# Scores two pairs ahead, unpadded queries, projections moved into other stages, and a compact inverse in all five layer norms

### What does this kernel compute?

```python
def _layernorm(x, axis=-1, eps=1e-05):
    m = jnp.mean(x, axis=axis, keepdims=True)
    v = jnp.var(x, axis=axis, keepdims=True)
    return (x - m) / jnp.sqrt(v + eps)

# _L0_attn_ref: a gated scan
    params = jnp.einsum('btc,dc->btd', x, W) + b
    gates, values = jnp.split(params, 2, axis=-1)
    gates = jax.nn.sigmoid(gates)
    values = jnp.tanh(values)
    _, hidden = jax.lax.associative_scan(_scan_op, (gates, values), axis=1)

# _L0_xattn_ref: causal cross-attention, 16 heads of 16 channels
    qp = q @ Wq.T
    kv = latent_kv @ Wkv_expand.T
    ...
    scores = jnp.einsum('bhqd,bhkd->bhqk', qh, kh) * inv_sqrt_d
    scores = jnp.where(causal, scores, jnp.finfo(scores.dtype).min)
    attn = jax.nn.softmax(scores, axis=-1)
    out = jnp.einsum('bhqk,bhkd->bhqd', attn, vh)
    return out @ Wout.T

    x = x + _L0_attn_ref(_layernorm(x), ...)
    x = x + _L0_xattn_ref(_layernorm(x), ctx_512, ...)
    x = x + _L0_ffn_ref(_layernorm(x), ...)      # router and experts
    x = x + _L1_attn_ref(_layernorm(x), ...)     # state space
    x = x + _L1_xattn_ref(_layernorm(x), ctx_512, ...)
    x = x + _L1_ffn_ref(_layernorm(x), ...)
```

### What was edited?

All five norms: the variance is written as four strips of 112 columns on four groups of 32 partitions, the square root and the reciprocal work on 128 x 112, and four small matmuls against `pick` spread the inverse over all partitions into PSUM, from where DVE multiplies. ACT calls a square root on one column ahead of each norm, and a sigmoid ahead of the first activation. The input is loaded in two halves. In the first sub-layer the second half uses the other four banks. The key projection goes from ahead of the first sub-layer into the second norm, the value projection from the second norm into the first pairs of the cross-attention. Queries are packed without padding (the keys carry the zeros), so their projection has two chunks. The scores are made two pairs ahead, the output projection is split in two halves, and the router's mixing weights move from behind the cross-attention to ahead of it. In the fourth norm's users, `ssm_dt(1)` goes before `ssm_bc(0)`.

```diff
+        def ln_var_pe(pe, k, hf):
+            pe.wait_ge(s_sq, 2 * k + hf + 1)
+            for c in range(KC):
+                for g in range(4):
+                    mm = pe.matmul(PS[32 * g:32 * g + 32, 2 + hf, 0:NQ], avg[:, 0:32], sq[:, hf, c, NQ * g:NQ * g + NQ],
+                                   start=c == 0, stop=c == KC - 1)
+            mm.then_inc(s_var, 1)
+
+        def ln_spread_pe(pe, k, hf):
+            pe.wait_ge(s_cen, 4 * k + 3 + hf)
+            for g in range(4):
+                rows = slice(32 * g, 32 * g + 32)
+                mm = pe.matmul(PS[:, 4 * (1 - hf) + g, 0:NQ], pick[rows, :], std[rows, hf, :], start=True, stop=True)
+            mm.then_inc(s_var, 1)
...
             for hf in range(2):
-                v.wait_ge(s_cen, 2 * k + hf + 1)
-                v.wait_ge(s_std, 2 * k + hf + 1)
-                own.step(v.reciprocal(stds[hf], stds[hf]))
-                v.tensor_tensor(both(xn, hf), both(xn, hf), cols(stds[hf]).unsqueeze(1).broadcast_to((P, KC, HB, T)),
-                                ALU.mult).then_inc(s_xn, 1)
+                v.wait_ge(s_std, 2 * k + hf + 1)
+                v.reciprocal(std[:, hf, :], std[:, hf, :]).then_inc(s_cen, 1)
+            for hf in range(2):
+                v.wait_ge(s_cen, 4 * k + hf + 1)
+                v.wait_ge(s_var, 4 * k + 3 + hf)
                 for c in range(KC):
+                    xc = half(xn, c, hf).rearrange("p (g b) t -> p g b t", g=4)
+                    r = PS[:, 4 * (1 - hf):4 * (1 - hf) + 4, 0:NQ].rearrange("p g (b t) -> p g b t", t=T)
+                    ins = v.tensor_tensor(xc, xc, r, ALU.mult)
+                ins.then_inc(s_xn, 1)
...
+            ln_mean_pe(pe, 1, 0)
+            pe.wait_ge(s_w2, 16 * 7)
+            cross_keys((0, 1))
+            ln_mean_pe(pe, 1, 1)
+            cross_keys((2, 3, 4))
+            ln_var_pe(pe, 1, 0)
+            cross_keys((5,))
+            ln_var_pe(pe, 1, 1)
+            cross_keys((6, 7))
+            pe.wait_ge(x_kc, 8)
+            for hf in range(2):
+                ln_spread_pe(pe, 1, hf)
...
+                for m in range(KC):
+                    for c in range(KC):
+                        mm = pe.matmul(bank(4 * (1 - hf) + m), wxq[:, c, m * P:(m + 1) * P], half(xn, c, hf), start=c == 0, stop=c == KC - 1)
+                    mm.then_inc(x_qm, 1)
...
-            for i in range(PAIRS):
-                if i + 1 < PAIRS:
-                    cross_scores(i + 1)
-                if i >= 1:
-                    cross_channels(i - 1)
-                cross_turn(i)
-                cross_values(i)
-            cross_channels(PAIRS - 1)
...
+            cross_scores(0)
+            cross_values_of_keys(0)
+            cross_values_of_keys(1)
+            cross_scores(1)
+            cross_turn(0)
+            cross_values_of_keys(2)
+            cross_values_of_keys(3)
+            cross_scores(2)
+            cross_values(0)
+            for i in range(1, PAIRS):
+                cross_turn(i)
+                cross_channels(i - 1)
+                if i + 2 < PAIRS:
+                    cross_scores(i + 2)
+                cross_values(i)
+            cross_out(0)
+            cross_channels(PAIRS - 1)
+            cross_out(1)
             ln_pe(pe, 2)
```

More of the change, by code:

```diff
@@ L24 @@
 BT = B * T
+NQ = NT // 4
 C = 256
@@ L94, in decoder @@
         sq = sb("sq", [P, 2, KC, NT])
-        std = sb("std", [P, NT])
-        stds = (std[:], sq[:, 0, 0, :])
+        std = sb("std", [P, 2, NQ])
+        pick = sb("pick", [P, P])
+        warm = sb("warm", [P, 6])
         avg = sb("avg", [P, P])
@@ L128, in decoder @@
         hid = sb("hid", [P, KC, NT], where=p2)
-        wxq = sb("wxq", [P, KC, XH * XDP], where=p2)
+        wxq = sb("wxq", [P, KC, C], where=p2)
         wxk = sb("wxk", [64, XH * XDP], where=p2)
@@ L264, in decoder @@
         p6.close()
-        s_x = sem("x_loaded")
+        s_x = [sem(f"x_loaded_{n}") for n in range(2)]
         s_w1 = sem("w1_loaded")
@@ L270, in decoder @@
         s_mean = sem("ln_mean")
-        s_cen = sem("ln_centred")
+        s_cen = sem("ln_centred_and_inverted")
         s_sq = sem("ln_squared")
-        s_var = sem("ln_var")
+        s_var = sem("ln_var_and_spread")
         s_std = sem("ln_std")
@@ L329, in _ @@
         def _(sp):
-            sp.dma_start(xT[:], A["xT"].rearrange("(c p) b t -> p c b t", p=P)).then_inc(s_x, 16)
+            for hf in range(2):
+                halves = slice(HB * hf, HB * hf + HB)
+                sp.dma_start(xT[:, :, halves, :], A["xT"][:, halves, :].rearrange("(c p) b t -> p c b t", p=P)).then_inc(s_x[hf], 16)
             sp.dma_start(w0[:], A["W0"].rearrange("(c p) n -> p c n", p=P)).then_inc(s_w1, 16)
@@ L435, in _ @@
             sp.wait_ge(s_out, 16 * B)
-        def ln_mean_pe(pe, k):
-            for hf in range(2):
[L440 to L445, removed]
-            for hf in range(2):
[L447 to L450, removed]
@@ L452, in ln_pe, with mean_bank, ln_mean_pe @@
-        def ln_pe(pe, k):
-            ln_mean_pe(pe, k)
-            ln_var_pe(pe, k)
+        def mean_bank(k, hf):
+            return bank(4 * (k == 1) + hf)
+        def ln_mean_pe(pe, k, hf):
+            pe.wait_ge(s_xr, 2 * k + hf + 1)
+            for c in range(KC):
+                mm = pe.matmul(mean_bank(k, hf), avg[:], half(xT, c, hf), start=c == 0, stop=c == KC - 1)
+            mm.then_inc(s_mean, 1)
+        def ln_var_pe(pe, k, hf):
[5 more added lines that the diff above has]
+            mm.then_inc(s_var, 1)
@@ new lines, in ln_spread_pe, with ln_pe @@
+        def ln_spread_pe(pe, k, hf):
[4 more added lines that the diff above has]
+            mm.then_inc(s_var, 1)
+        def ln_pe(pe, k):
+            for hf in range(2):
+                ln_mean_pe(pe, k, hf)
+            for hf in range(2):
+                ln_var_pe(pe, k, hf)
+            for hf in range(2):
+                ln_spread_pe(pe, k, hf)
@@ L456, in both, with ln_warm_act, ln_square_act, ln_std_act @@
         def both(t, hf):
             return t[:, :, HB * hf:HB * hf + HB, 0:T]
-        def ln_square_act(act, k):
+        def ln_warm_act(act, k):
+            act.activation(warm[:, k:k + 1], epsc[:], ACT.Sqrt)
+        def ln_square_act(act, k, hf):
+            act.wait_ge(s_cen, 4 * k + hf + 1)
+            act.activation(sq[:, hf, :, :].rearrange("p c (b t) -> p c b t", t=T), both(xn, hf), ACT.Square).then_inc(s_sq, 1)
+        def ln_std_act(act, k, hf):
+            act.wait_ge(s_var, 4 * k + hf + 1)
+            act.activation(std[:, hf, :], PS[:, 2 + hf, 0:NQ], ACT.Sqrt, bias=epsc[:]).then_inc(s_std, 1)
@@ L461, in ln_square_act, with ln_act @@
+        def ln_act(act, k):
+            ln_warm_act(act, k)
             for hf in range(2):
-                act.wait_ge(s_cen, 2 * k + hf + 1)
-                act.activation(sq[:, hf, :, :].rearrange("p c (b t) -> p c b t", t=T), both(xn, hf), ACT.Square).then_inc(s_sq, 1)
-        def ln_std_act(act, k):
+                ln_square_act(act, k, hf)
             for hf in range(2):
-                act.wait_ge(s_var, 2 * k + hf + 1)
-                act.activation(stds[hf], PS[:, 2 + hf, 0:NT], ACT.Sqrt, bias=epsc[:]).then_inc(s_std, 1)
@@ L470, in ln_act @@
-        def ln_act(act, k):
-            ln_square_act(act, k)
-            ln_std_act(act, k)
+                ln_std_act(act, k, hf)
         def ln_dve(v, own, k):
@@ L476, in ln_dve @@
                 v.wait_ge(s_mean, 2 * k + hf + 1)
[L477 removed]
+                v.tensor_tensor(both(xn, hf), both(xT, hf), mean_bank(k, hf).unsqueeze(1).broadcast_to((P, KC, HB, T)),
                                 ALU.subtract).then_inc(s_cen, 1)
             for hf in range(2):
[L480 removed]
                 v.wait_ge(s_std, 2 * k + hf + 1)
[L482 to L484 removed]
+                v.reciprocal(std[:, hf, :], std[:, hf, :]).then_inc(s_cen, 1)
+            for hf in range(2):
+                v.wait_ge(s_cen, 4 * k + hf + 1)
+                v.wait_ge(s_var, 4 * k + 3 + hf)
+                for c in range(KC):
+                    xc = half(xn, c, hf).rearrange("p (g b) t -> p g b t", g=4)
+                    r = PS[:, 4 * (1 - hf):4 * (1 - hf) + 4, 0:NQ].rearrange("p g (b t) -> p g b t", t=T)
+                    ins = v.tensor_tensor(xc, xc, r, ALU.mult)
+                ins.then_inc(s_xn, 1)
             v.wait_ge(s_xn, 2 * k + 2)
@@ L492, in _ @@
             g.memset(xn[:], 0.0).then_inc(s_const, 1)
+            own.step(g.memset(pick[:], 0.0))
+            for r in range(3):
+                own.step(g.memset(pick[32 * r:32 * r + 1, :], 1.0))
+            g.memset(pick[96:97, :], 1.0).then_inc(s_const, 1)
+            g.wait_ge(s_const, 4)
             own.step(g.memset(ident[:], 0.0))
@@ L634, in _ @@
         def _(pe):
[L635 to L644, removed]
+            pe.wait_ge(s_const, 1)
+            for hf in range(2):
+                ln_mean_pe(pe, 0, hf)
+            for hf in range(2):
+                ln_var_pe(pe, 0, hf)
```

(147 more changed lines are left out.)

4 lines of the change are left out of this document (2 added, 2 removed).

### Where does the old version spend its time?

The page is one execution under the profiler, slowest core; times in us unless marked ns, Lnnn a source line. Parts: engine busy times, 40 slices in busy tenths (PEclk is TensorE's granted clock), DMA queues, the critical chain, the costliest instruction groups (busy, mean ns, idle before and its releaser), DMA issues.

```text
span 1313.5 us, 18948 instructions
## 1 busy us (share of the span) xinstructions
PE 1107.3 (84%) x7248; PEld 620.8 (47%) x7248; DVE 889.3 (68%) x1242; ACT 580.8 (44%) x825; POOL 687.3 (52%) x407
## 2 busy tenths in 40 slices
PE   7877789778377777757999979999999999999881
PEld 3466445333377767753444424444444444444341
DVE  3443654364899999964556675777777777776347
ACT  4322311155688888721233235444455444445310
POOL 2000000201789898811466527888888888887600
PEclk9865889889555555558999978999999999999995
DMA  8000000030344545302111101000000000000000
GB/s 261 0 3 2 0 0 1 0 79 5 99 139 116 141 116 140 88 1 75 50 49 56 54 4 31 16 17 16 16 16 32 16 16 16 16 4 4 9 4 29
DMA packets 34822, 57.05 MB, mean 43 GB/s; under 512 B 10378, under 2 KB 22314, under 8 KB 34740
## 3 DMA queue, kind: packets, MB, share of 16 engines
q1 hardware_dynamic: 34740, 55.93, 14.9%
HBM read 52.67 MB, written 1.38 MB: 41 GB/s over the span
## 4 chain that ended last, share of the span: by engine, by line
PE 48%; issue 23%; DVE 21%; POOL 5%; ACT 2%; DMA 1%; SPq 0%; DVEq 0%; POOLq 0%; ACTq 0%
PE PS L1047 10%; PE PS L1013 6%; PE PS L1030 5%; PE PS L1036 5%; PE PS L952 4%; PE PS L961 4%; PE PS L1058 3%; DVE dec L1626 2%; DVE cn L1758 2%; PE PS L972 2%; PE PS L1064 2%; DVE mt L1635 2%; DVE rt L1614 2%; DVE rt L1617 2%; DVE rmp L1734 1%
## 5 line engine op out<-in xcount | busy, mean ns | idle before, releaser
L1734 DVE TENSOR_REDUCE rmp<-PS 128x1 f32<-128x500 f32 x336 | 211.2, 675 | 99.4 <-PE PS L1013 99.1
L1404 ACT ACTIVATE pe<-PS 125x896 f32<-125x896 f32 x192 | 172.2, 916 | 217.1 <-PE PS L1036 213.6
L592 POOL TENSOR_TENSOR psm<-psm,pe 125x896 f32<-125x896 f32 x96 | 199.9, 2082 | 38.3 <-ACT pe L1404 33.3
L1047 PE MATMUL PS<-pe,kvr 125*64 125x448 f32 x768 | 165.3, 552 | 0.0
L588 POOL TENSOR_TENSOR psm<-pe 125x896 f32<-125x896 f32 x48 | 105.1, 2189 | 55.4 <-ACT pe L1404 30.0
L514 POOL MEMSET dtc<- 64x1024 f32 x1 | 0.9, 944 | 233.2 <-DVE xT L1558 233.2
L891 PE MATMUL PS<-rc,rb 64*64 64x56 f32 x2048 | 63.1, 312 | 68.8 <-POOL rc L532 68.8
L1013 PE MATMUL PS<-khi,qa 128*128 128x500 f16 x336 | 111.4, 390 | 5.3 <-DVE rmp L1734 2.4
L903 PE MATMUL PS<-uh,mt 128*128 128x32 f32 x512 | 115.6, 402 | 0.0
L903 PEld LDWEIGHTS PS<-uh,mt 128*128 128x128 f32 x512 | 111.5, 330 | 3.2
L615 POOL TENSOR_TENSOR cn<-cn 96x448 f32<-96x448 f32 x64 | 70.3, 1127 | 76.5 <-PE PS L972 56.2
(11 more groups left out here) (290 smaller groups left out, 2001.7 us busy)
## 6 DMA issues: line engine op xcount, KB each, us to landing
frac<-time_scratch SPq DMA_DIRECT2D x64, 224.0 KB, 4.2
ab<-decay_scratch SPq DMA_DIRECT2D x64, 224.0 KB, 3.7
kvx<-in_ctx_dram SPq DMA_DIRECT2D x16, 375.0 KB
lwq<-in_Lwq_dram SPq DMA_DIRECT2D x16, 128.0 KB, 2.1
lwo<-in_Lwo_dram SPq DMA_DIRECT2D x16, 128.0 KB, 2.1
qb<-qa SPq DMA_DIRECT2D x16, 112.0 KB, 2.3
lwc<-in_Lwc_dram SPq DMA_DIRECT2D x16, 96.0 KB, 1.9
xT<-in_xT_dram SPq DMA_DIRECT2D x1, 1024.0 KB, 5.2
```

The source lines that it names most:

```text
L592: g.tensor_tensor(psm[:, k, :, :], psm[:, k, :, :], tile[nth], ALU.add).then_inc(c_pa, 1)
L1047: mm = pe.matmul(PS[DC * hf:DC * hf + DC, 4, 0:NT], kvr[:, b % 3, j, :], pe3[:, j % TILES, hf, :], start=j == 0, stop=j == KT - 1)
L1404: act.activation(pe3[:, j % TILES, :, :], PS[0:KP, 2 * (j % 2):2 * (j % 2) + 2, 0:NT], ACT.Exp).then_inc(c_ex, 1)
L1734: v.tensor_reduce(rmp[:, n // QB, n % QB:n % QB + 1], PS[:, (6 if b == 0 else 5) + n % 2, 0:S // 3], AX, ALU.max).then_inc(c_mr, 1)
```

### How fast was the old version?

| what | value |
|---|---|
| median of 3 runs | 1315.14 us (1311.89 to 1315.83) |
| the profiled execution | 1315.32 us, span 1313.5 us |
| busy in that span | PE 1107.3 us (84%), DVE 889.3 us (68%), POOL 687.3 us (52%), ACT 580.8 us (44%) |
| granted PE clock, first eight of 40 slices, in tenths | 9 8 6 5 8 8 9 8 |

### Faster or slower?

Run time went down by 3.0%.

The changed kernel takes 1277.68 us (median of 4 runs, 1269.42 to 1278.88) against 1315.49 us: 37.8 us less, a ratio of 0.9698 with a 95% interval from 0.9648 to 0.9749. A second set of four runs, taken later, gave 1280.65 us (1275.19 to 1285.22) against 1315.32 us, 0.9748 (0.9714 to 0.9783). The profiled execution took 1278.75 us, span 1277.0 us.

The account below looks back on a forecast made before the run. Up to the cross-attention's end at 134.3 us it took one chain over PE, DVE and ACT to set the time. Savings of 11 + 12 + 8 + 11 = 42 us gave 1273 us, between 1259 and 1289 us.

Parts of the forecast that it names:

- Three later norms: The three norms after the second: shorter reciprocals, second half ready 3.5 to 4 us sooner in each, about 11 us saved.
- Start and first sub-layer: Kernel start: shorter reciprocals, halved input, parameters not behind key copies; first scan near 19 us, 11 us saved.
- Second norm and queries: Second norm: inverse saves 4 us; query projection: last copy loses about 8 us against the norm's end; 12 us in all.
- The pair loop and its ends: Cross-attention pairs: scores two ahead fill PE's 8.8 us wait; with earlier output half and moved mixing weights 8 us saved.
- The rest of the kernel: The kernel outside the four counted savings: should keep its pace.
- The way to end slower: First sub-layer and after loop: denser start lowers clock to 5 or 6 tenths, costing some 50 us, 1323 us; slower 0.03.

### Why was the prediction right in its total, and where its steps missed?

Measured were 1277.7 and, in a second set, 1280.7 us, against 1273 us forecast and a range from 1259 to 1289 us; the forecast saving of 42 us was 37.8 and 34.7 us.

That the total came so close is in part luck: its terms missed by +6.4 us (later norms), -5.2 us (first sub-layer), -2.1 us (queries) and -2.7 us (loop), and of the stages forecast to keep their pace some gave back 5.2 us and others gained 3.2 us.

The main cause of the outcome, about half of it, is the shorter norms. Reading DVE's timelines, the five norms went from 72.8 to 42.2 us, 30.5 us less, and with their arithmetic put back as before, their early table calls (a square root or a sigmoid on one column, ahead of need) taken out, and all else of the change kept, the kernel took 1299.3 us: 18.7 to 21.6 us of the gain are gone, 14.6 us remain against the kernel before. The rest is the rearrangement of the first two sub-layers. In the profile of that kernel 6.1 us of the loss lie in the state space, which the norms do not touch, and its loop ran 2.6 us faster than in the changed kernel, so read by stages the norms' share is 17 to 19 us: about 13 us for the compact inverse, less what the stages behind it hand back, and about 6 us for the early calls. This rests on one profile of each kernel, at clocks that differ, and is good to a few microseconds only.

- *Three later norms, forecast to save 11 us by shorter reciprocals.* The mechanism held, the size was too small: 5.6, 6.7 and 5.1 us, 17.4 in all. The forecast took the reciprocals, 2.95 us each, to shrink to 0.75 us; they shrank to about 0.84 us. The spread cost 0.5 us of PE a half, 1 us in all, as forecast. What the forecast left out was the variance: written as four strips of 112 columns it took PE 0.59 us a half in the third norm, 1.2 us in all, after 3.3 us. The rows before, then after:

```profile
138.36 3.27 PE L449 MATMUL PS<-sq,avg 128*128 128x448 f32 x8 [1.73 <-ACT sq L463]
```

```profile
117.33 0.59 PE L454 MATMUL PS<-sq,avg 128*32 128x112 f32 x16 [0.73 <-ACT sq L482]
118.76 0.59 PE L454 MATMUL PS<-sq,avg 128*32 128x112 f32 x16 [0.84 <-ACT sq L482]
```

  With the compact inverse kept and the early table calls taken out, the three norms took 25.9 us, so 14.3 of the 17.4 us are the inverse with its variance and 3.1 us the calls.
- *Start and first sub-layer, forecast to save 11 us, with the first scan near 19 us, by shorter reciprocals, the input in halves and no key copies ahead of the projection.* This step failed: 5.8 us, and the scan started at 24.4 us. The first norm ended 7.4 us sooner and the projection behind it started 7.5 us sooner, but its first four products took 3.3 us at a granted clock of 0.60, against 1.9 us at 1.00 before, and ACT still waits 3.6 us for the first half's sum before the second. With the inverse put back on all 448 columns and all else kept, the norm ended 4.6 us later, the same products took 1.9 us at a clock of 1.00, and the first sub-layer ended at the same 33.8 us: the compact inverse gained nothing there. With the early table calls taken out too it ended at 36.9 us, the products at 3.0 us and a clock of 0.58. So 3.2 of the 5.8 us go with the early calls and 2.6 us with the rearrangement; what lowers the clock of these products is not shown.
- *Second norm and queries, forecast to save 12 us.* 9.9 us came, from other places than forecast. The norm gave 6.7 us instead of 4: with all norm arithmetic as before 2.2 us of that were there already, from key projections in place of value projections inside it; the early calls gave 1.0 us and the inverse 3.4 us more. The queries gave 3.3 us instead of 8: the projection's work shrank by 6.0 us, so it could not give 8, and less of it now runs while DVE still works on the second half.
- *The pair loop and its ends, forecast to save 8 us.* 5.3 us in the profiles, of which 1.9 us are the mixing weights that moved out of it. The wait for turned probabilities fell as forecast, from 8.8 to 1.4 us; with the scores put back to one pair ahead the kernel took 1294.5 us, the wait was 8.8 us again and the loop 7.5 us longer. The value projection took part of that back at the start, as forecast: from the first maximum to the third DVE needed 12.5 us after 9.5 before. How long the loop is depends as much on the granted clock: the same 1153 matmuls took 62.4 us at 0.67 and 52.5 us at 0.90.
- *The rest of the kernel, forecast to keep its pace.* This failed at two places right behind a norm. After the fourth, 1.8 us were given back, where the first four products took 3.3 us at a clock of 0.50 after 1.8 us before; after the fifth, 3.4 us, because PE now waits for the first weights of the next sub-layer, which land 3.1 us after the norm. With those weights issued ahead of two larger tables PE started 0.1 us behind the norm. About 3 us came back elsewhere: 0.5 us in router and experts, 1.7 us in the state space, 1.0 us at the end.
- *The way to end slower, a granted clock pulled down by the denser start.* A lower clock came in small: the first projection of the changed kernel took 14.0 us instead of 12.3, 1.7 us more. In the profiles the loop's clock was no lower than before, 0.67 against 0.65.

What stays open is what decides the granted clock of the pair loop in one execution, and with it how the gain is split to the microsecond: in seven profiles after the change and its variants the loop ran at 0.63 to 0.90. Taking out the early table calls cost 3.7 to 6.7 us with the compact inverse, and 11.0 us with the inverse of before; in the two profiles of the latter, 5.3 us are a loop at 0.74 instead of 0.87 and 2.8 us a slower stretch of the state space.

### What carries over to other kernels?

A value that is the same on all partitions can be inverted on a quarter of the columns, with the strips on four partition groups, and spread by four small matmuls: here 0.84 us instead of 2.95 us an inverse, for 0.5 us of PE. But measure the gain at the end of the stage that reads the result, for the second half's work hid the next stage's first half, and 12.2 of 25.3 us were handed back. A table load that stands between two functions of a chain (1.28 us here) can be moved into an earlier wait of the engine. When a stage comes to its end sooner, look at once which loads were timed by its start.

### What did the runs show of the hardware?

Identical instructions ran at different granted clocks in different executions: the pair loop, with PE busy for 91% of it at 0.67 and for 86% at 0.90, took 62.4 and 52.5 us, and four runs of one kernel spread over 10 us, the slower the lower the mean clock. In single stretches the value went from 0.50 (1.2 GHz; 93 to 106 us of the changed kernel) to 1.00 (2.4 GHz; 34 to 51 us). The Trainium skill, "TensorE: Matmul & The Clock Gate", Part 1, says of the matmuls that run at the lower level when a kernel starts that their number is "run-variable", and puts the penalty of that ramp at under 1% of a typical kernel span. The 9.9 us here are 0.8% of 1277 us, but they lie in the middle of the kernel, so they do not test that figure.

A change of ACT's table took 1.28 us, with the next function 0.02 us behind it and the one before ending 0.02 us ahead of it (in the kernel without the early calls: square to 10.92 + 1.79 = 12.71 us, load at 12.73, root at 14.03 us). The Trainium skill, "ScalarE: Activation LUTs", section "What ACT_TABLE_LOAD costs", gives 1283 ns for the load, with which the trace agrees, and 1380 ns more for a drain. These rows show 1.32 us in all between the two functions, and for this kernel the measurement decides.
